# Waiting for the newest gathered rows on GpSimd in a two-layer graph network

## The diff under test

Behind every second group of layer one and every fourth of layer two, GpSimd waits until the rows of that group, the newest that it has asked for, have landed. The gathers themselves, their order, the tables and the rings are the same.

```diff
 K0 = PASSES * GROUPS
+REST_1 = 2
 BATCHES = ((0, 2), (3, 5), (6, 8), (9, 10), (11, 12))
+REST_2 = 4
...
                 for j in range(GT):
                     gather(G[:, g * GT + j, 0:F], q_tab[:, :], k * GT + j).then_inc(landed[g], 16)
+                if k % REST_1 == REST_1 - 1:
+                    pool.wait_ge(landed[g], 64 * (k // GROUPS + 1))
...
                 for t in tiles:
                     gather(ring(t), x1_tab[:, :], t).then_inc(rows_landed[q % 4], 16)
+                if n % REST_2 == REST_2 - 1:
+                    pool.wait_ge(rows_landed[q % 4], 16 * (sum(SIZES[q % 4:q:4]) + tiles.stop - FIRST[q]))
```

## The program it belongs to

```python
def L0(x, edge_index, W1, b1, W2, b2, W3, b3):
    h = x @ W1 + b1
    h_i, h_j = h[dst], h[src]
    m = relu(concatenate([h_i, h_j - h_i]) @ W2 + b2)
    m = relu(m @ W3 + b3)
    return relu(segment_max(m, dst))

def L1(x, src, dst, ...):
    logit = leaky(ld[dst] + ls[src] + be)          # ld, ls: x @ we_dst, x @ we_src
    ev = exp(logit - segment_max(logit, dst)[dst])
    a = ev / segment_sum(ev, dst)[dst]
    c = segment_sum((x @ w_proj + b_proj)[src] * a, dst)
    h = relu(relu(concatenate([elu(c), x]) @ w1 + b1) @ w2 + b2)
    return gamma * (h - mean(h)) / sqrt(var(h) + EPS) + beta

x = layernorm(x + L0(x, ...))
x = layernorm(x + L1(x, ...))
```

## The kernel as it stood

| | before |
|---|---|
| time, median of 3 runs | 4315.22 us (4314.06 to 4319.45) |
| profiled execution: its own time; span | 4308.81 us; 4307.1 us |
| GpSimd busy | 3079.9 us, 72% |
| TensorE busy | 2768.1 us, 64% |
| VectorE busy | 2395.7 us, 56% |
| chain that ended last, share of GpSimd and of "issue" | 53% and 19% |
| TensorE waiting for gathered rows in layer one (L827) | 388.8 us, 169 times, longest 5.8 us |
| broadcasts of the lists by SyncE | 185 of 768 to 896 KB, in both layers |

### Profiler output for the unedited kernel

One profiled execution on the slowest core, in us unless ns is written; L12 is line 12 of the kernel. 1 busy time (PEld: TensorE's weight loads), 2 busy tenths in 40 slices (PEclk: granted clock), 3 DMA queues, 4 the chain that ended last, 5 costly groups with the idle time before them and its releaser, 6 DMA issues.

```text
span 4307.1 us, 58137 instructions
## 1 busy us (share of the span) xinstructions
PE 2768.1 (64%) x15588; PEld 2171.5 (50%) x15588; DVE 2395.7 (56%) x7924; ACT 1610.0 (37%) x2475; POOL 3079.9 (72%) x3261
## 2 busy tenths in 40 slices
PE   3888778778778777777665455545445555544556
PEld 3766666666666666666523333333334333433433
DVE  4676656655655665655535545545544544554566
ACT  1555445544544454444442222222222222222214
POOL 4777777777777777777377777777777777777750
PEclk7999989999999999998866656556666655666667
DMA  6755555554555555554132322322322222232231
GB/s 155 228 172 155 160 162 154 158 165 153 157 167 153 155 165 156 156 159 153 51 95 79 87 78 79 87 79 79 87 79 79 82 83 79 79 87 79 79 91 53
DMA packets 407854, 511.96 MB, mean 119 GB/s; under 512 B 102789, under 2 KB 323495, under 8 KB 407527
## 3 DMA queue, kind: packets, MB, share of 16 engines
q0 software_dynamic: 104832, 216.49, 19.1%
q1 hardware_dynamic: 67734, 186.14, 12.1%
q10 hardware_dynamic: 234962, 105.61, 8.9%
HBM read 492.20 MB, written 15.68 MB: 118 GB/s over the span
## 4 chain that ended last, share of the span: by engine, by line
POOL 53%; issue 19%; PE 14%; DMA 6%; DVE 4%; ACT 2%; ACTq 2%; DVEq 0%; SPq 0%; POOLq 0%
POOL G L504 41%; POOL X L504 12%; PE bank L952 5%; PE bank L924 2%; DMA G<-q_tab,srcT 2%; DVE Z L1309 1%; ACTq L335 1%; DMA X<-x_tab,srcT 1%; PE bank L828 1%; DMA G<-x_tab,srcT 1%; PE bank L912 1%; PE bank L835 1%; PE bank L827 1%; PE bank L852 1%; DMA meta<-Z 1%
## 5 line engine op out<-in xcount | busy, mean ns | idle before, releaser
L504 POOL DMA_INDIRECT G<-q_tab,srcT x1612 | 1530.3, 949 | 513.5 <-issue 485.9
L504 POOL DMA_INDIRECT G<-x_tab,srcT x832 | 789.4, 949 | 299.5 <-issue 244.1
L504 POOL DMA_INDIRECT X<-x_tab,srcT x780 | 740.1, 949 | 237.7 <-issue 228.8
L1152 DVE TENSOR_TENSOR accT<-accT,bank 128x128 f32 x1612 | 454.1, 282 | 757.7 <-PE bank L852 738.1
L827 PE MATMUL bank<-ident,G 128*128 128x128 f32 x1612 | 482.5, 299 | 443.7 <-DMA G<-q_tab,srcT 388.8
L1309 DVE SCALAR_TENSOR_TENSOR Z<-Z,evr,bank 128x128 f32 x1612 | 551.2, 342 | 180.5 <-issue 93.2
L828 PE MATMUL bank<-Z 128*128 128x128 f32 x3224 | 621.3, 295 | 0.0
L1298 DVE TENSOR_SCALAR Z<-iota,relT,evr 128x128 f32<-128x128 f32 x1612 | 556.5, 358 | 3.8 <-ACT evr L690 3.4
L828 PEld LDWEIGHTS bank<-Z 128*128 128x128 f32 x3224 | 551.9, 214 | 0.0
L1134 DVE TENSOR_TENSOR_SCAN Z<-Z,bank 128x512 f32<-128x512 bf16 x403 | 513.2, 1273 | 45.7 <-PE bank L835 45.7
L827 PEld LDWEIGHTS bank<-ident,G 128*128 128x128 f32 x1612 | 246.2, 153 | 483.0 <-DMA G<-q_tab,srcT 423.2
(11 more groups left out here) (200 smaller groups left out, 3349.4 us busy)
## 6 DMA issues: line engine op xcount, KB each, us to landing
Z<-p_tab ACTq DMA_DIRECT2D x1560, 64.0 KB
Z<-meta SPq DMA_DIRECT2D x62, 896.0 KB
Z<-meta SPq DMA_DIRECT2D x61, 832.0 KB
Z<-meta SPq DMA_DIRECT2D x62, 768.0 KB
G<-q_tab,srcT POOLq DMA_INDIRECT x1612
G<-x_tab,srcT POOLq DMA_INDIRECT x832
X<-x_tab,srcT POOLq DMA_INDIRECT x780
x_tab<-X SPq DMA_DIRECT2D x13, 264.0 KB, 2.0
```

Source lines behind the costliest of these rows:

```text
L504: return pool.indirect_dma_start(to, None, of, bass.IndirectOffsetOnAxis(ap=srcT[:, t:t + 1], axis=0))
L1152: v.tensor_tensor(win, win, bank[6 + k % 2][:, j * 128:(j + 1) * 128], ALU.add).then_inc(acc_ok, 1)
```

## Measured

New time over old: 1.1352, so slower.

The kernel with the waits takes 4897.03 us (median of 8 runs, 4895.26 to 4903.41) against 4315.48 us before: a ratio of 1.1352, 95% interval 1.1339 to 1.1364, so 582 us more. The profiled execution has a span of 4901.1 us, 594.0 us more than before: of the two profiled executions, the one before took 4308.81 us, somewhat under its median, and the one after 4902.81 us, somewhat over.

What follows compares the result with a forecast made beforehand. The prediction took GpSimd's stream of gathers to bound both edge stages. It summed 4315 us before, 402 us for layer one's waits and 146 us for layer two's to 4863 us, and forecast 4865 us, range 4740 to 5020.

Steps and rivals of the forecast that it cites:

- GpSimd bounds both stages: Both edge layers: GpSimd starts a gather every 1.25 us and hardly ever stands, so anything between gathers moves the end.
- The price of a wait: Both layers: each wait costs the newest gather's start-to-landing time less the 1.25 us that pass anyway.
- Layer one's term: 201 waits in layer one, a quarter in broadcasts at 3.5 us, others 1.5 us, mean 2.0 us: 402 us.
- Layer two's term: 108 waits in layer two at 1.35 us each, from a landing 2.60 us after the gather's start: 146 us.
- TensorE did lose clock between slower groups: TensorE: more cost than the sum could come from it losing clock between slower groups; no size given.
- nothing is made up later: After the waits: GpSimd's delay is not recovered later, as nothing else is as full.
- The way to not slower: Both layers: fewer outstanding rows shorten 3224 gathers by 0.1 us each, ending near 4300 us; chance same 0.02, faster 0.02.

## Looking back

### Why the prediction was right

The main cause of the 582 us: GpSimd issues one gather every 1.25 us in both layers, with no pause beyond the fixed 0.30 us between two gathers, nothing else is as full, and 309 times the change makes it stand until rows have landed that it asked for a moment ago. The waits that the profile shows, less those 0.30 us each, add up to 595 us, and the span grew by 594 us. When the same waits named rows asked for earlier, the kernel took 4322.2 us against 4314.8 us. The prediction was 4865 us, 4740 to 5020, a sum of two terms that make 548 us; the time is 4897 us.

- That GpSimd bounds both stages, so that each hole moves the end one for one, was right. With the waits of layer one alone, its gathers took 413.5 us longer and the kernel 410.7 us longer; layer two then took 2019.6 us, as before.
- The price of a wait, start to landing of the newest gather less the 1.25 us to the next, was the right form. The Trainium skill, in "Perfetto Trace Analysis", section "DMA Instruction — SWDGE (GPSIMD)", says that the profile ends such an instruction when its descriptors are generated and not when the data has moved; the trace agrees: a gather that ended at 1020.03 us released TensorE at 1021.73 us. So the 0.94 us of a gather's row must not be read as its latency.
- Layer one's term, 402 us, measured 415 us. It put a quarter of the waits in SyncE's broadcasts of the edge lists (768 to 896 KB each) at 3.5 us, and the others at 1.5 us. Long waits were fewer and dearer: 42 of 201 were over 2.5 us, at 4.04 us less 0.30 us, that is 3.74 us, and the others cost 1.93 less 0.30, that is 1.63 us. That the sum came so near is in part luck, as the fewer long waits made up for about half of the higher prices. With the broadcasts cut to 16 columns from the second pass on, 6 of the 42 were left and the kernel took 71 us less.
- Layer two's term, 146 us, was the mis-sized one: it measured 180 us, 1.67 us a wait where 1.35 us was forecast. The landing had been timed by TensorE's start, 2.60 us after the gather's. GpSimd goes on 0.21 us later than TensorE after the same landing (1021.94 against 1021.73 us), so an ordinary wait costs about 1.5 us: the median wait is 1.81 us, less 0.30. And 11 of the 108 waits were over 2.5 us, 3.1 us on average; the sum had no such waits in layer two. In the trace, ten of the 11 end less than 7 us after SyncE issues a broadcast of 832 KB (13 of the 97 shorter ones do), and the longest, 4.62 us, ends while SyncE reads back x_tab in 13 blocks of 256 KB. No run took this traffic of layer two away, so that it causes them is not shown.
- TensorE did lose clock between slower groups, from a mean of 0.94 to 0.88 of full speed over 1000 to 1500 us, but GpSimd did not feel it: it stood for TensorE in layer one 12 times for 5.1 us, against 17 times for 5.2 us before, and all but one of the 12 are the fixed gap; that one, 1.8 us, is one of the 201 waits.
- That nothing is made up later was right but for 9.7 us behind the last gather, which go with the waits of layer two (9.3 us with those alone). The last rows were read long after their gather had started, 31.0 us before (first pair of lines) and 21.4 us after (second pair). TensorE's waits in between are for VectorE, none for rows. From TensorE's start on the logits of the last unit of 26 tiles (4154.39 us before, 4748.05 us after) it is 152.7 and 153.1 us to the end, though a wait of GpSimd of 4.62 us, up to 4771.82 us, lies in between: that wait did not move the end.

```profile
4174.41 0.94 POOL L504 DMA_INDIRECT G<-x_tab,srcT  x1 [0.30 <-issue]
...
4205.41 0.27 PE L922 MATMUL bank<-ident,G 128*10 128x128 f32 x1
...
4778.06 0.94 POOL L506 DMA_INDIRECT G<-x_tab,srcT  x1 [0.30 <-issue]
...
4799.44 0.27 PE L928 MATMUL bank<-ident,G 128*10 128x128 f32 x1
```

- The way to not slower, shorter gathers with fewer rows outstanding, did not come about: the median gather of layer one took 947 ns against 944 ns, the minimum 939 against 940.

### What to carry to other kernels

Before putting a wait into an engine's stream, ask whether that engine is the one that is full: here nearly all of what 309 waits cost went into the time, since GpSimd had no pause to take it up. Price the wait from the trace as start to landing of what it names, less the time to the engine's next start, and count apart those that meet other traffic on the DMA engines. If a wait is wanted at all, and older work serves, name that: on rows one group older in layer one and one unit older in layer two, all but one of the 309 waits together cost 0.2% in place of 13.5%.

### What the runs showed of the hardware

- One landing released TensorE and GpSimd 0.21 us apart, both in quiet traffic (1021.73 and 1021.94 us) and in a broadcast (1082.09 and 1082.30 us).
- A 64 KB gather landed, by TensorE's start, 2.64 us after its own start, 0.94 us of it GpSimd's busy time, and 4.98 us in a broadcast at 265 to 408 GB/s. The Trainium skill, in "DMA: Bandwidth & Descriptors", section "Anatomy of one DMA — SWDGE (gpsimd) path", gives about 2.0 us plus the bytes over 436 GB/s; for 64 KB that makes an estimate of 2.15 us, 0.5 us short of the quiet case here.
- The pace of the gathers did not depend on how many were outstanding: right behind a wait the next ones start 1.25 us apart (1021.94, 1023.19, 1024.44 us), as the gathers of the kernel before do in their unbroken stream.
